# Edge ranking: the marks of the paired blocks move from VectorE to ScalarE, and the edge steps are metered over batches 0 to 10

**Profile.** The page is one execution under the profiler, slowest core; times in us unless marked ns, Lnnn a source line. Parts: engine busy times, 40 slices in busy tenths (PEclk is TensorE's granted clock), DMA queues, the critical chain, the costliest instruction groups (busy, mean ns, idle before and its releaser), DMA issues. The chain is left out here.

```text
span 2529.3 us, 38220 instructions
## 1 busy us (share of the span) xinstructions
PE 2157.0 (85%) x10080; PEld 1146.6 (45%) x10080; DVE 2164.3 (86%) x4852; ACT 1047.4 (41%) x2928; POOL 1029.5 (41%) x1007
## 2 busy tenths in 40 slices
PE   3599998989899899999999999893458888888887
PEld 3233343334344344554545544462235555555555
DVE  7699999999899897887888888773578999999994
ACT  2201111111111114877777777662234454444442
POOL 5400000000000006767677676103777777777500
PEclk9799999999999999999999999996568988888998
DMA  7599999999999999999999999996112222222200
GB/s 138 152 263 268 261 272 267 242 254 284 264 280 269 256 285 285 258 252 233 269 245 239 254 252 235 225 224 143 23 31 56 60 41 60 60 56 61 58 26 16
DMA packets 872083, 469.06 MB, mean 185 GB/s; under 512 B 83233, under 2 KB 863601, under 8 KB 871362
## 3 DMA queue, kind: packets, MB, share of 16 engines
q1 hardware_dynamic: 444386, 246.59, 41.3%
q10 hardware_dynamic: 396192, 211.20, 35.7%
q0 software_dynamic: 31296, 8.92, 3.8%
HBM read 449.33 MB, written 17.20 MB: 184 GB/s over the span
## 5 line engine op out<-in xcount | busy, mean ns | idle before, releaser
L806 PE MATMUL acc<-turned,h_items 128*128 128x512 f32 (+1 forms) x3120 | 1398.3, 597 | 78.3 <-DVE turned L1058 76.5
L1058 DVE STREAM_TRANSPOSE turned<-raw 128x2048 f32<-128x2048 f32 (+3 forms) x360 | 875.4, 2432 | 111.3 <-DMA raw<-in_adj_dram 83.6
L806 PEld LDWEIGHTS acc<-turned,h_items 128*128 128x128 f32 x3120 | 576.6, 193 | 764.2 <-issue 568.1
L719 POOL DMA_INDIRECT edge_lists<-pay,slot x480 | 467.1, 973 | 919.9 <-DVEq L373 749.1
L1326 POOL DMA_INDIRECT gath<-node_table,source x480 | 495.2, 1032 | 152.6 <-issue 145.5
L924 ACT ACTIVATE side_lane<-iota_lane,lane_edge 128x128 bf16<-128x128 bf16 x1472 | 441.3, 387 | 137.0 <-issue 66.0
L1694 DVE CUSTOM_DVE_ANT_0 junk<-as_rows,maskT 128x384 bf16<-128x384 f32 x640 | 319.5, 553 | 23.9 <-PE as_rows L1362 21.7
L1026 DVE TENSOR_SCALAR hot_blk<-iota_tail,valid 128x80 bf16<-128x80 bf16 x1472 | 241.4, 266 | 36.8 <-PE hist_ps L767 33.6
L1362 PE MATMUL as_rows<-asT,part_sel 96*128 96x384 bf16 x640 | 196.9, 359 | 73.8 <-DVE mx L1694 72.7
L1411 PE MATMUL experts<-w_sb,hidden 128*128 128x128 f32 x1184 | 192.2, 315 | 0.0
L1411 PEld LDWEIGHTS experts<-w_sb,hidden 128*128 128x128 f32 x1184 | 176.5, 224 | 27.6 <-issue 26.3
(11 more groups left out here) (269 smaller groups left out, 1791.7 us busy)
## 6 DMA issues: line engine op xcount, KB each, us to landing
raw<-in_adj_dram SPq DMA_DIRECT2D x456, 256.0 KB
raw<-in_adj_dram ACTq DMA_DIRECT2D x456, 256.0 KB
raw<-in_adj_dram ACTq DMA_DIRECT2D x228, 320.0 KB
raw<-in_adj_dram SPq DMA_DIRECT2D x228, 320.0 KB
lane_bc<-edge_lanes SPq DMA_DIRECT2D x20, 768.0 KB, 6.5
edge_lists<-pay,slot POOLq DMA_INDIRECT x480
gath<-node_table,source POOLq DMA_INDIRECT x480
x_rows<-x ACTq DMA_DIRECT2D x20, 256.0 KB, 4.5
```

The source lines that it names most:

```text
L719: nc.gpsimd.indirect_dma_start(lists, bass.IndirectOffsetOnAxis(ap=slot[:, j:j + 1], axis=0), pay[:, j:j + 1], None, bounds_check=NBLK * C ...
L806: mm = nc.tensor.matmul(acc[par][:, 0:cols], h_items[:, COFF[c] + b, :], t[:, 0:cols // 32, b, :], start=False, stop=False, skip_group_che ...
L1058: v.transpose(turned[:, c % NT, 0:n].rearrange("p (g w) -> p g w", g=groups), span[:, 0:groups, piece * nb * 32:(piece + 1) * nb * 32]).th ...
```

**Timings so far.**

| | before |
|---|---|
| median of 3 runs | 2531.9 us |
| profiled execution: own time / span | 2531.08 / 2529.3 us |
| busy PE / DVE / ACT / POOL | 2157.0 / 2164.3 / 1047.4 / 1029.5 us |
| chunk transposes on DVE (360, 128x2048 or 128x2560) | 875.4 us, mean 2432 ns |
| ACT copy of 128x512 f32 (`uT`) | mean 595 ns |
| DVE accumulator read behind a count | mean 83 ns |
| start of batch 0 | 96.6 us |
| last product of pass one starts | 1729.1 us |

**Computes.**

```python
# N = 10000 nodes, D = 128; adj is 10000 x 10000 f32; 524288 edges with ids up to 32767
x = x + relu(adj @ (item_feat @ W_item.T + b_item) + layernorm(x) @ W_user.T + b_user)   # pass one
x = x + ffn(layernorm(x)[None], ...)[0]                                                  # pass two
# ffn: h = x @ W_gat; per edge src -> dst: e = leaky_relu(a_src[src] + a_dst[dst]);
#      softmax of e over the edges of each dst; agg = segment_sum(h[src] * alpha, dst)
#      layernorm(agg), top 2 of 4 experts per node, gated gelu experts
```

**Modification.** The marks of a pair are made by ScalarE as relu(1 - 2 |pair - b|), two activations per pair, once with the sum (40 counts, in batch 7 from chunk 9 and batch 8) and once more for the rank (batches 9 and 10), into eight buffers in space of the edge chain. VectorE keeps the scan and the predicated copy of each pair. The budget is 1.52 us per chunk up to batch 7, chunk 7, and 1.6 us in batches 9 and 10, with the overshoot of a chunk carried to the next; ScalarE's loop over batches 3 to 10 is unrolled.

```diff
-    BASE_AFTER = 6
+    BASE_AFTER = 8
+    COUNT_FROM = (7, 9)
+    READY_BY = (7, 7)
+    NSAME = 8
+    SECOND = 0.5 - 0.5 / SHARE
...
-            yield from step(v.scalar_tensor_tensor(out=pair_of, in0=keep, scalar=float(-PAIRS), in1=blk_of,
+            yield from step(v.scalar_tensor_tensor(out=pair_of, in0=keep, scalar=SECOND - PAIRS, in1=blk_of,
                                                    op0=ALU.mult, op1=ALU.add), UC)
...
+            v.nop().then_inc(s_pair, 1)
+            yield "pairs"
+            dve.wait_ge(s_both, PAIRS)
             first, second = tot[:, 0:PAIRS], tot[:, PAIRS:NBLK]
-            for b in range(PAIRS):
-                yield from step(v.scalar_tensor_tensor(out=same, in0=pair_of, scalar=iota_blk[:, b:b + 1], in1=share,
-                                                       op0=ALU.is_equal, op1=ALU.mult,
-                                                       accum_out=both[:, b:b + 1]), UC)
...
             for b in range(PAIRS):
-                yield from step(v.scalar_tensor_tensor(out=same, in0=pair_of, scalar=iota_blk[:, b:b + 1], in1=share,
-                                                       op0=ALU.is_equal, op1=ALU.mult), UC)
-                yield from step(v.tensor_tensor_scan(count, same, same, both[:, b:b + 1], ALU.add, ALU.max), UC)
-                yield from step(v.copy_predicated(rank, same.bitcast(I32), count), UC)
+                dve.wait_ge(s_same, b + 1)
+                member = members[b % NSAME]
+                yield from step(v.tensor_tensor_scan(count, member, member, both[:, b:b + 1], ALU.add, ALU.max), UC)
+                v.copy_predicated(rank, member.bitcast(I32), count).then_inc(s_ranked, 1)
+                yield 0.1 + UC / 960.0
+                dve.wait_ge(s_ranked, b + 1)
...
+        credit = [0.0]
         def run_prep(steps, budget):
-            spent = 0.0
-            while spent < budget:
+            credit[0] += budget
+            while credit[0] > 0.0:
                 cost = next(steps, None)
-                if cost is None or cost == "bases":
+                if cost is None or cost in ("pairs", "bases"):
+                    credit[0] = 0.0
                     return False
-                spent += cost
+                credit[0] -= cost
             return True
...
-            PREP_US = 1.1
-            RANK_US = 0.9
+            PREP_US = 1.52
+            RANK_US = 1.6
...
+                def member(b, out, **sums):
+                    ins = nc.scalar.activation(apart[b % 2], pair_of, ACT.Abs, bias=iota_blk[:, b:b + 1], scale=-1.0)
+                    ins.then_inc(s_apart, 1)
+                    aparts[0] += 1
+                    act.wait_ge(s_apart, aparts[0])
+                    return nc.scalar.activation(out, apart[b % 2], ACT.Relu, bias=ones[:, 0:1], scale=-2.0, **sums)
+                counting = [(COUNT_FROM[0], c) for c in range(COUNT_FROM[1], NLD)] + [(BASE_AFTER, c) for c in range(NLD)]
+                ranking = [(i, c) for i in range(BASE_AFTER + 1, HIST_FROM) for c in range(NLD)][:-6]
...
+                def pairs(i, c):
+                    if (i, c) == COUNT_FROM:
+                        act.wait_ge(s_pair, 1)
+                    if (i, c) in counting:
+                        for b in share_of(counting, (i, c)):
+                            member(b, members[b % NSAME], accum_out=both[:, b:b + 1]).then_inc(s_both, 1)
+                    if (i, c) in ranking:
+                        for b in share_of(ranking, (i, c)):
+                            if b >= NSAME:
+                                act.wait_ge(s_ranked, b - NSAME + 1)
+                            member(b, members[b % NSAME]).then_inc(s_same, 1)
                 def load(i, c):
                     load_span(act, i, c, (2, 3))
+                    pairs(i, c)
                     sides(i, c - SIDE_LAG)
...
-                def prepare(i):
-                    if going[0] or i > BASE_AFTER:
-                        going[0] = run_prep(prep_chain, RANK_US if i > BASE_AFTER else PREP_US)
+                def prepare(i, c):
+                    if (i, c) <= READY_BY:
+                        if going[0]:
+                            going[0] = run_prep(prep_chain, 1e9 if (i, c) == READY_BY else PREP_US)
+                    elif i > BASE_AFTER and going[0]:
+                        going[0] = run_prep(prep_chain, RANK_US)
```

More of the change, by code:

```diff
@@ L221, in adj_ffn_kernel @@
         s_z = psem("histogram_cleared")
+        s_pair = psem("pairs_ready")
+        s_both = psem("pairs_counted")
+        s_same = psem("pair_members_ready")
+        s_ranked = psem("pair_ranked")
         s_tot = psem("totals_ready")
@@ L226, in adj_ffn_kernel @@
         s_slot = psem("slots_ready")
+        members = [t[:, k * UC:(k + 1) * UC].bitcast(F32) for k in range(HC // UC) for t in (bufC, edge_x)]
+        apart = [edge_y[:, k * UC:(k + 1) * UC].bitcast(F32) for k in range(2)]
+        pair_of = edge_y[:, 2 * UC:3 * UC].bitcast(F32)
+        assert len(members) == NSAME
         e_halves = edge_index.rearrange("a (p h c) -> a h p c", p=P, h=2)
@@ L320, in prep_steps @@
             rank, keep = c[4].bitcast(F32), c[5].bitcast(F32)
-            pair_of, share = c[6].bitcast(F32), c[7].bitcast(F32)
             short = codeB[:, 0:UC]
@@ L331, in prep_steps @@
             yield from step(v.tensor_scalar(keep, blk_of, float(P + PAIRS), None, ALU.is_ge), UC / 2)
-            yield from step(v.scalar_tensor_tensor(out=pair_of, in0=keep, scalar=float(-PAIRS), in1=blk_of,
+            yield from step(v.scalar_tensor_tensor(out=pair_of, in0=keep, scalar=SECOND - PAIRS, in1=blk_of,
                                                    op0=ALU.mult, op1=ALU.add), UC)
-            yield from step(v.tensor_scalar(share, keep, 1.0 / SHARE - 1.0, 1.0, ALU.mult, ALU.add), UC / 2)
             yield from step(v.memset(rank, 0.0), UC / 2)
+            v.nop().then_inc(s_pair, 1)
+            yield "pairs"
+            dve.wait_ge(s_both, PAIRS)
             first, second = tot[:, 0:PAIRS], tot[:, PAIRS:NBLK]
-            for b in range(PAIRS):
-                yield from step(v.scalar_tensor_tensor(out=same, in0=pair_of, scalar=iota_blk[:, b:b + 1], in1=share,
-                                                       op0=ALU.is_equal, op1=ALU.mult,
-                                                       accum_out=both[:, b:b + 1]), UC)
             yield from step(v.tensor_scalar(first, both[:, :], ROUND, None, ALU.add))
@@ L650, in adj_ffn_kernel @@
             s_rowst = [sem(f"rows_stored{k}") for k in range(2)]
+            s_apart = sem("pair_distances_ready")
             s_dve = sem("vector_step")
@@ L926, in sides, with share_of @@
                         ins.then_inc(s_side, 1)
+                def member(b, out, **sums):
[4 more added lines that the diff above has]
+                    return nc.scalar.activation(out, apart[b % 2], ACT.Relu, bias=ones[:, 0:1], scale=-2.0, **sums)
+                aparts = [0]
+                counting = [(COUNT_FROM[0], c) for c in range(COUNT_FROM[1], NLD)] + [(BASE_AFTER, c) for c in range(NLD)]
+                ranking = [(i, c) for i in range(BASE_AFTER + 1, HIST_FROM) for c in range(NLD)][:-6]
+                def share_of(places, place):
+                    k = places.index(place)
+                    return range(k * PAIRS // len(places), (k + 1) * PAIRS // len(places))
+                def pairs(i, c):
[9 more added lines that the diff above has]
+                            member(b, members[b % NSAME]).then_inc(s_same, 1)
                 def load(i, c):
                     load_span(act, i, c, (2, 3))
+                    pairs(i, c)
                     sides(i, c - SIDE_LAG)
@@ L982, in tail @@
                     act.wait_ge(s_ytst, NB * 16)
-                for i in range(3):
+                for i in range(HIST_FROM):
                     body(i, i % 2)
-                with act.Fori(0, (HIST_FROM - 3) // 2) as k:
-                    body(k * 2 + 3, 1)
-                    body(k * 2 + 4, 0)
                 act.wait_ge(s_z, 1)
@@ L1062, in body @@
                         else:
-                            prepare(i)
+                            prepare(i, c)
                         if c == 3:
@@ L1095, in _ @@
                     body(i, i % 2)
-                    if i == BASE_AFTER and going[0]:
-                        going[0] = run_prep(prep_chain, 1e9)
+                    if i == BASE_AFTER:
+                        run_prep(prep_chain, 1e9)
+                        going[0] = True
                 run_prep(prep_chain, 1e9)
```

**Estimate beforehand.** The prediction took batches 0 to 10 to be bound by VectorE: 56 us saved less 43 us idle gives about 14 us, with pass two untouched, hence 2518 us, range 2494 to 2544.

**Outcome.** Change in run time: -0.35%.

The changed kernel takes 2522.5 us (median of 17 runs, 2514.5 to 2528.6) against 2531.9 (17 runs as well): a ratio of 0.9965 with a 95% interval of 0.9956 to 0.9974, 9 us.

A forecast was written before the change was run, and what follows sets the result against it.

The forecast's parts named there:

- VectorE bounds batches 0 to 10: Batches 0 to 10: VectorE is the limit, busy 79.93 of 80 us in one stretch; the eleven batches take 878.8 us.
- 56 us saved, without the overlap of records: Batches 0 to 10: counting (31.3 us) and marking (27.9 us) leave VectorE, 59 us in all, some 56 without overlap.
- 43 us of VectorE idle while the counts run elsewhere: Rest of batch 7 and batch 8: no edge steps on VectorE, so some 43 us of it lie idle.
- The prediction's sum: Whole kernel: 56 us saved less 43 us idle gives about 14 us; pass two is untouched.
- Batch 8 at about 73 us: Rest of batch 7 and batch 8: loads (20.5 MB at 280 GB/s) and TensorE hold them at about 73 us.
- Batches 9 and 10 at about 84 us each: Batches 9 and 10: all of the scan and the copy, 75.1 us, fall here, about 84 us each.
- An activation at 0.56 us, 90 us in all: ScalarE: 160 activations of 480 elements at an estimated 0.56 us each, 90 us in all.
- The way to slower: Batches 8 to 10: late ScalarE activations delay loads; 88 us each, plus 30, 2562 us; slower by over 1%: 0.12.

**Why the prediction came out.**

The main cause that the runs show: the marks for the ranks left VectorE in batches 9 and 10, where VectorE sets the pace. With them put back on VectorE and all else as changed, the kernel took 2547.4 us instead of 2522.5, so they are worth 25 us there. Without them the rest of the change (the counts moved, scans and copies packed into batches 9 and 10, ScalarE's loop unrolled) makes the kernel 15 us slower than before, although VectorE has 31 us of counting less to do. The measured 9 us is what is left of the two. VectorE's busy time tells the same: over batches 0 to 10 it fell by 49 us and its idle time rose by 44, as the new timetable leaves it without work while the counts are made elsewhere.

With the counts put back on VectorE, in the stretch where it stood idle, the time was 2521.9 us: which engine makes them there does not matter. With the metering alone changed it was 2533.0 us against 2532.3: nothing either.

How much of the 9 us comes from the unrolled loop stays open, as it was not run alone. In the kernel before, ScalarE's next load issue came 5.6 to 6.5 us after its last store at each of three turns of its loop (0.3 us inside the loop's body), and VectorE waited 18.1 us for loads behind them (4.2, 6.1, 7.8); in the changed kernel none of these waits is longer than 1.9 us. The 25 us of the rank marks do not hang on this, as both of the kernels compared there have the loop unrolled.

Point by point, as the prediction had it:

- *VectorE bounds batches 0 to 10.* Shown for batches 9 and 10 of the changed kernel: with the rank marks back, they grew by 30.9 us, VectorE busy 199.1 of 205.1 us. For the kernel before it holds in the main, 834.5 of 878.8 us busy, but 18.1 us of the 44.3 us idle are the waits behind the turns of ScalarE's loop. The prediction put the unrolling of that loop at nothing, without a reason.
- *56 us saved, without the overlap of records.* Too large. The records add up to 59 us, but VectorE's busy time fell by 48.9 us over the kernel (2164.3 to 2115.4): neighbouring records overlap by more than was allowed for.
- *43 us of VectorE idle while the counts run elsewhere.* In batches 7 and 8 it was idle for 52.9 us, before for 8.8. Batches 0 to 6 had 14 us more idle time than before and batches 9 and 10 had 14 us less, neither of which was in the sum; that the net rise over batches 0 to 10, 44.4 us, is so near to 43 is luck in part. The subtraction, saved less idle, was the right one: 49.5 less 44.4 leaves 5.2 us in the two traces, and the medians differ by 9.4. The prediction's sum was put at about 14 us, hence 2518 us, though 56 less 43 is 13.
- *Batch 8 at about 73 us.* This step missed: 81.1 us in the trace, and 76.6 us in the one with the rank marks back on VectorE, where batch 8 is the same. The prediction counted only load rate and TensorE there. In the trace VectorE waited 27.9 us for raw loads, half of which ScalarE issues between its counts. With the counts back on VectorE the batch took 72.4 us in the trace of that kernel's shortest run, so the counts on ScalarE cost this batch 4 to 9 us in these traces, which is argued from single executions and not shown. None of it is seen at the end of the kernel: the median without the counts on ScalarE was the same.
- *Batches 9 and 10 at about 84 us each.* 90.8 and 83.4 us, together 6 us more than that.
- *An activation at 0.56 us, 90 us in all.* Mis-sized: 0.69 us each, 110.8 us and 7.4 us of accumulator reads. The estimate was taken from a copy without a bias column. VectorE shows no wait for a mark; whether the longer activations made batch 8's loads later is not shown.
- *The way to slower, ScalarE's activations late, so that raw loads and VectorE wait and batches 8 to 10 run at 88 us.* In batch 8 it may have come about in part, as said above. It did not in batches 9 and 10: VectorE waited 1.1 us for loads and for no mark.

What bounds such a gain from above shows in the kernel in which the rank marks alone went to ScalarE, with scans and copies spread over batches 7 to 10 and the loop unrolled: 2518.6 us, half the work taken off VectorE and no smaller gain shown. In those batches TensorE (busy 291.7 of 301.2 us) and the loads (280 GB/s; VectorE waited 34.7 us for them) held the pace. Against the kernel with the metering alone, 2533.0 us, that is 14 us, for the marks and the unrolled loop together.

**What to carry to other kernels.**

Work taken off the binding engine pays only where that engine has other work to do at that moment (the counts, put back into VectorE's idle stretch, cost nothing: 2521.9 against 2522.5 us); add up its idle time over the whole stretch, before and after, and not its busy time alone. A step on which the next phase depends (here: counts, then bases, then ranks), moved to another engine, can leave the binding engine empty for its length and crowd what comes after. So spread what stays over as many batches as there are, and look for the next bound: with the work spread, TensorE was busy 291.7 of 301.2 us in batches 7 to 10, while VectorE had 41 us to spare. And run each part of a change alone, also one that looks like housekeeping, as an unrolled loop does: it can carry a gain that is then put down to the part one had in mind.

**What the runs showed of the hardware.**

ScalarE's activations on 480 f32 elements took 0.69 us where a bias column goes in, although the copy of 512 took 0.595 us without one; in the trace of before the same engine's ReLU of 512 elements with a bias column took 0.687 us, 92 ns more than the copy. The Trainium skill's page "ScalarE: Activation LUTs", in the section "What ACT_TABLE_LOAD costs", gives about 280 ns plus 0.833 ns per element with a bias column, and 93 ns for each such operand; by that an estimate for 480 elements is 680 ns, and the trace, with 690, agrees.

On VectorE the scan of 480 elements took 1.20 us, the mark 0.70 us, so what was left on VectorE is 1.88 of 2.58 us per ranked pair. The Trainium skill's page "DVE: opcode table, instruction layouts, handler registers and perf-mode slots" says in section 6, "Datapath and trigger behaviour", that the scan runs at half throughput; in the trace of before the scan took 4.38 us for 2048 elements and 1.20 for 480, an operation of the mark's kind (SCALAR_TENSOR_TENSOR) 2.25 and 0.70 us, so that each further element costs 2.03 and 0.99 ns, and the trace agrees.

At the turns of ScalarE's loop in the kernel before, ahead of batches 5, 7 and 9, 5.6, 6.1 and 6.5 us went by from the issue of the last store to that of the next load, against 0.3 us inside the loop's body and less than 0.1 us in the unrolled kernel. With the metering alone changed and the loop kept, VectorE waited 10.0 us for a raw load behind one such turn, and TensorE stood idle for 9.7 us; its granted clock was 0.50 between 830 and 835 us, the lower of its two levels (1.2 GHz).
